# Nine normalisations of a transformer block have their scaling moved from VectorE to ScalarE

## The chip, the cores and the metric

The kernel runs on all 8 cores of one Trainium2 chip, with no traffic between them. Four sequences of 512 rows are split over the cores by halves: each core computes the first stages for a whole sequence (two halves, called c = 0 and 1) and the last stages for its own 256 rows. The metric is device time in microseconds of the slowest core.

## The reference, cut to what matters

Each `_layernorm` below is one of the normalisations that the change touches; `layer_norm` inside the two attentions is applied in other code.

```python
def _layernorm(x, axis=-1, eps=1e-05):
    m = jnp.mean(x, axis=axis, keepdims=True)
    v = jnp.var(x, axis=axis, keepdims=True)
    return (x - m) / jnp.sqrt(v + eps)
...
    x = L0_attn_x
    x = x + 0.5 * _L0_ffn_ref(_layernorm(x, axis=-1), ...)    # 8 experts of 176, top 2
    x = x + _L0_attn_ref(_layernorm(x, axis=-1), ...)         # gated linear attention, a scan
    x = x + 0.5 * _L0_ffn_ref(_layernorm(x, axis=-1), ...)
    x = x + 0.5 * _L1_ffn_ref(_layernorm(x, axis=-1), ...)    # 8 experts of 512, top 2
    x = x + _L1_attn_ref(_layernorm(x, axis=-1), ...)         # spiking attention
    x = x + 0.5 * _L1_ffn_ref(_layernorm(x, axis=-1), ...)
    return x
```

## The kernel before

Rows of x lie on the 128 partitions, a half being two tiles of 128x128 (T = 2, W = 256 columns once turned). The stages are two calls of the small FFN (`up0`, `down0`, steps for both halves: calls 0 to 3) with the scan (`scan.0`, `scan.1`) between them, the large FFN on both halves (`up1`, `down1`, `sum1`: calls 4 and 5), the spiking attention (`fire.0`, `fire.1`, `look`) and the large FFN on the core's own rows (call 6, written `up1.2`, `down1.2`, `sum1.2` in the orders). All experts are computed for all rows; `route` makes the gates.

Every engine runs a list of steps in an order written out by hand or by a planner: `TENSOR_ORDER`, `SCALAR_ORDER`, `VECTOR_ORDER`, `GPSIMD_ORDER`. A word such as `up1.1:3-4` means steps 3 and 4 of `up1` in instance 1. Semaphores make a step wait for what it needs; an engine never passes a waiting step. `idle` steps on TensorE are products of a tile of zeros (`keep_busy`, L413), 3 or 5 at a time, 256 columns each. Some `idle` steps also wait for a named step of VectorE.

There are eleven normalisations, `norm.0` to `norm.10`. In nine of them (not 8 and 9) the chain is: VectorE `stats` (L503, bn_stats, one per tile), VectorE `moments` (two bn_aggr at L456 and one small add of epsilon at L458), GpSimd `rstd` = (var + eps)^-0.5 (L462), VectorE `norm` (L509, two tensor_scalar of 128x128), TensorE turns the two tiles (L561, in `norm.10` L556), ScalarE copies the turned tiles to `xT_hi` or `xT_whole` (L581, in `norm.10` L577), VectorE makes `xT_lo` (L518, L514). `norm.8` and `norm.9` belong to the spiking attention: only `stats`, `moments` and `rstd` are made, and `fire` (L958) uses `rstd` when it adds the bias to q, k and v; TensorE turns x itself (L550). The scan uses the same helper `moments` for its own variance (L877, L456, L458, then POOL `arstd`).

In the attention, after `fire.1`, VectorE makes the spikes (L958, L965, L969, L977), ScalarE squares (L933), GpSimd takes powers (L944); then `look` on TensorE: step 0 is the bias product, 1 `kv early`, 2 and 5 `qT`, 3 and 4 `half late` and `kv late`, 6 `near`, 7 `out`, 8 and 9 the projections. ScalarE copies `qT_own` (L1068), VectorE makes `fired` (L1089), `variance` (L1098), the output spikes (L1103) and x_own (L1109). VectorE's `own.0:1` (L1119) gathers the core's own rows. In the large FFN one expert's output goes from `sum1` on ScalarE (L1325) over TensorE's turn (L1335) to VectorE (L1368); the last expert (`down1` steps 14 and 15) is computed in rows and added by `last1` (L1350) and L1368.

Of the kernel before, what the change touches and what calls it, by code (L numbers as in the profile page):

```python
# [164 lines left out]
def in_order(text):  # L165
# [13 lines left out]
    idle.5:0-3 norm.0:0 idle.5:4-5 route.0:0 up0.0:0-1 idle.5:6-7 up0.0:2-3 route.0:1 norm.1:0 up0.0:4-5 idle.5:8  # L179
    spread0.0:0 route.1:0 up0.0:6-7 down0.0:0-1 up0.0:8 turn.0:0 route.1:1 up0.0:9-10 down0.0:2 up0.1:0 down0.0:3  # L180
    up0.1:1 down0.0:4 up0.1:2 spread0.1:0 down0.0:5 up0.1:3 idle.5:9 up0.1:4 idle.5:10-11 up0.1:5 turn.0:1 down0.1:0
    up0.1:6 norm.2:0 up0.1:7 scan.0:0-1 down0.1:1 scan.0:2 up0.1:8 scan.0:3-4 up0.1:9 scan.0:5-6 up0.1:10 scan.0:7
    down0.1:2-5 scan.0:8-11 idle.0:0 norm.3:0 scan.0:12 idle.6:0 scan.0:13 scan.1:0-1 scan.0:14 scan.1:2-3 scan.0:15
# [5 lines left out]
    down0.3:1 up0.3:9 down0.3:2 up0.3:10 norm.6:0 down0.3:3-5 up1.0:0-1 route.4:0 up1.0:2-3 down1.0:0 up1.0:4-5
    down1.0:1 up1.0:6-7 down1.0:2 sum1.0:0 down1.0:3-4 norm.7:0 up1.0:8-9 down1.0:5 up1.0:10 down1.0:6-7 up1.0:11-12  # L190
    route.5:0 sum1.0:1 down1.0:8-9 up1.0:13-14 down1.0:10 sum1.0:2 up1.0:15 up1.1:0 down1.0:11 sum1.0:3 up1.1:1
    down1.0:12-13 sum1.0:4 up1.1:2-3 down1.0:14 up1.1:4 sum1.0:5 down1.0:15 up1.1:5 down1.1:0-1 sum1.0:6 down1.1:2
    up1.1:6 sum1.0:7 up1.1:7 down1.1:3-4 sum1.1:0 down1.1:5 up1.1:8-9 down1.1:6 up1.1:10 sum1.1:1 down1.1:7 norm.8:0
# [7 lines left out]
    up0.0:5-6 split0.0:4 route.1:0 up0.0:7-8 split1.0:0-1 route.1:1 up0.0:9-10 split1.0:2-3 turn.0:0 up0.1:0-4 rows.0:0
    up0.1:5 turn.0:1 norm.2:0 up0.1:6-7 scan.0:0-3 up0.1:8-9 split1.0:4 scan.0:4 up0.1:10 norm.3:0 scan.0:5 scan.1:0-3
    split1.0:5 scan.1:4 split1.0:6 scan.0:6 split1.0:7 norm.4:0 scan.1:5 up0.2:0-3 route.2:0 up0.2:4 scan.1:6 up0.2:5-6
    route.2:1 up0.2:7-8 split1.0:8 norm.5:0 up0.2:9 split1.0:9 up0.2:10 split1.0:10 up0.3:0-1 route.3:0 up0.3:2-3
    split1.0:11 route.3:1 split1.0:12 up0.3:4-9 split1.0:13-14 up0.3:10 norm.6:0 up1.0:0-3 split1.0:15 up1.0:4-5
    sum1.0:0 up1.0:6 route.4:0 up1.0:7-8 norm.7:0 sum1.0:1-2 up1.0:9-11 sum1.0:3 up1.0:12-15 sum1.0:4-5 up1.1:0-3
    sum1.0:6 route.5:0 sum1.0:7 up1.1:4-6 sum1.1:0 up1.1:7 sum1.1:1-2 up1.1:8-11 sum1.1:3-4 up1.1:12 norm.8:0
    up1.1:13-14 sum1.1:5-6 up1.1:15 fire.0:0-1 norm.9:0 fire.1:0-1 look.0:0-3 norm.10:0 up1.2:0-6 route.6:0 sum1.2:0
# [1444 lines left out]
```

## Time and profile before

| | |
|---|---|
| median of 3 runs | 194.27 us (194.15 to 194.69) |
| the profiled execution | 195.55 us |
| its span, slowest core (7) | 193.8 us |
| spans of the 8 cores | 191.8 to 193.8 us |
| TensorE, matmul | 188.2 us busy, 97% |
| VectorE | 147.8 us, 76% |
| ScalarE | 95.5 us, 49% |
| GpSimd | 77.8 us, 40% |

Busy time is the union of an engine's instructions. TensorE's 209 products of zeros are counted as busy like any other. Line numbers are those of the kernel before.

### The profile page before, as it was taken

The page shows a single profiled execution, that of the slowest core. Times are in us where ns is not written, and L with a number is a line of the kernel's source. Part 1 is how long each engine was busy: PE and PEld are TensorE (multiplying, and loading weights), DVE is VectorE, ACT ScalarE, POOL GpSimd, SP SyncE. Part 2 cuts the span into 40 slices and gives each one's busy share as a digit, 9 for nine tenths or more (in the row PEclk, how much of TensorE's full clock was granted, in tenths as well). Part 3 has the DMA queues.
Part 4 walks back from the last instruction along what each step waited for, and adds up shares of the span by engine and source line. Part 5 has one row for each costly group of instructions (what it writes and reads, how often), then busy time and mean ns, then how long its engine had stood idle before and what let it go on. Part 6 is the DMA issues. An engine that isn't in the chain of part 4 may idle for free.

```text
span 193.8 us, 4360 instructions; the slowest of 8 cores (191.8 to 193.8 us)
## 1 busy us (share of the span) xinstructions
PE 188.2 (97%) x1542; PEld 177.0 (91%) x1542; DVE 147.8 (76%) x460; ACT 95.5 (49%) x265; POOL 77.8 (40%) x94
## 2 busy tenths in 40 slices
PE   7999999999999999999999999999999989999993
PEld 5889998999898999999999999999988777999992
DVE  1288777899698778958979867989878966677853
ACT  3166454640550334552467747657475421676550
POOL 5110496001031056948655854146541611253620
PEclk9999999999999999999999999999999999998999
DMA  5999634000000005342000000000000000000000
GB/s 114 197 323 320 218 110 108 5 0 0 3 2 3 0 7 159 109 110 59 0 0 3 0 0 3 2 2 3 0 0 3 0 0 5 0 0 5 0 0 27
DMA packets 5383, 9.20 MB, mean 47 GB/s; under 512 B 754, under 2 KB 2162, under 8 KB 5362
## 3 DMA queue, kind: packets, MB, share of 16 engines
q1 hardware_dynamic: 5074, 8.83, 16.1%
q8 instruction: 12, 0.20, 0.4%
q10 hardware_dynamic: 288, 0.10, 0.2%
q14 instruction: 9, 0.07, 0.1%
HBM read 8.80 MB, written 0.13 MB: 46 GB/s over the span
## 4 chain that ended last, share of the span: by engine, by line
PE 94%; DVE 2%; issue 1%; POOL 1%; ACT 0%; DVEq 0%; POOLq 0%
PE bank L413 89%; PE bank L1335 3%; PE bank L561 1%; PE bank L628 0%; DVE x_own L1368 0%; POOL rstd L462 0%; ACT gw L1079 0%; DVE x_own L1350 0%; PE bank L556 0%; PE bank L753 0%; PE bank L550 0%; DVE fired L1089 0%; DVE stats L503 0%; PE bank L771 0%; DVE x_own L1109 0%
## 5 line engine op out<-in xcount | busy, mean ns | idle before, releaser
L413 PE MATMUL bank<-xT_hi,w_hi 128*128 128x256 f32 x162 | 48.9, 302 | 0.0
L1267 ACT ACTIVATE hid<-bank,cols 128x256 f32<-128x256 f32 x96 | 38.8, 477 | 18.3 <-PE bank L413 18.2
L413 PE MATMUL bank<-xT_lo,w_hi 128*128 128x256 f32 x162 | 45.3, 280 | 0.0
L413 PE MATMUL bank<-xT_hi,w_lo 128*128 128x256 f32 x162 | 45.3, 280 | 0.0
L1286 POOL TENSOR_TENSOR h_lo<-hid,h_hi 128x512 fp32r<-128x512 f32 x21 | 30.8, 1466 | 35.4 <-DVE h_hi L1276 35.4
L413 PEld LDWEIGHTS bank<-xT_hi,w_hi 128*128 128x128 f32 x162 | 30.7, 190 | 0.2 <-issue 0.2
L413 PEld LDWEIGHTS bank<-xT_hi,w_lo 128*128 128x128 f32 x162 | 30.8, 190 | 0.0
L413 PEld LDWEIGHTS bank<-xT_lo,w_hi 128*128 128x128 f32 x162 | 30.7, 190 | 0.0
L413 PE MATMUL bank<-idle_rows 128*128 128x256 bf16 x209 | 29.2, 292 | 1.2 <-POOL idle_rows L1587 1.1
L1161 ACT ACTIVATE s_buf<-bank 128x256 f32<-128x256 f32 x44 | 16.9, 384 | 25.5 <-PE bank L413 25.3
L1276 DVE CAST h_hi<-hid 128x512 fp32r<-128x512 f32 x44 | 23.3, 539 | 7.2 <-ACT hid L1267 3.8
L1436 POOL TENSOR_TENSOR w_lo<-raw,w_hi 128x256 fp32r<-128x256 f32 x32 | 22.7, 742 | 13.9 <-ACT w_hi L1428 13.8
L413 PE MATMUL bank<-h_hi,w_hi 128*128 128x256 f32 x88 | 26.1, 297 | 0.0
L413 PEld LDWEIGHTS bank<-idle_rows 128*128 128x128 bf16 x209 | 21.2, 105 | 5.4 <-POOL idle_rows L1587 1.1
L1168 DVE TENSOR_TENSOR hid<-bank,s_buf 128x256 f32<-128x256 f32 x44 | 18.4, 422 | 10.0 <-ACT s_buf L1161 9.5
L413 PE MATMUL bank<-h_lo,w_hi 128*128 128x256 f32 x88 | 24.9, 283 | 0.0
L413 PE MATMUL bank<-h_hi,w_lo 128*128 128x256 f32 x88 | 24.8, 282 | 0.0
L413 PE MATMUL bank<-w_down,hid 128*128 128x128 f32 x176 | 22.7, 275 | 0.0
L413 PEld LDWEIGHTS bank<-w_down,hid 128*128 128x128 f32 x176 | 21.4, 191 | 0.6 <-issue 0.5
L462 POOL TENSOR_TENSOR rstd<-mom,small 128x2 f32<-128x2 f32 x11 | 8.2, 747 | 32.0 <-DVE mom L458 32.0
L413 PEld LDWEIGHTS bank<-h_hi,w_lo 128*128 128x128 f32 x88 | 16.9, 192 | 0.1
L413 PEld LDWEIGHTS bank<-h_hi,w_hi 128*128 128x128 f32 x88 | 16.8, 191 | 0.2
(184 smaller groups left out, 332.3 us busy)
## 6 DMA issues: line engine op xcount, KB each, us to landing
raw<-in_w SPq DMA_DIRECT2D x16, 256.0 KB, 2.9
rows<-in_rows SPq DMA_DIRECT2D x1, 836.5 KB, 11.3
gw<-in_w SPq DMA_DIRECT2D x1, 512.0 KB, 8.4
w_down<-in_w SPq DMA_DIRECT2D x1, 448.0 KB, 9.9
gw<-in_w SPq DMA_DIRECT2D x1, 384.0 KB, 7.9
gw<-in_wt SPq DMA_DIRECT2D x1, 320.0 KB, 9.9
x<-in_x SPq DMA_DIRECT2D x2, 128.0 KB, 3.0
gw<-in_w SPq DMA_DIRECT2D x2, 128.0 KB, 4.7
```

Source lines behind the costliest of these rows:

```text
L413: return nc.tensor.matmul(dst, lhsT, rhs, start=start, stop=stop)
L462: return nc.gpsimd.tensor_tensor(dst, mo[:, :, 1], neg_half[:, 0:dst.shape[1]], ALU.pow)
L561: last = nc.tensor.transpose(side(c)[:, cut(t)], rows_[t], ident)
L1161: nc.scalar.activation(s_buf[:, n % 2, :], half_of(UP[n % 2], 0), ACT.Silu).then_inc(f_silu, 1)
L1168: nc.vector.tensor_tensor(half_of(hid[:, G % HIDS, :], t % 2), half_of(UP[n % 2], 1), s_buf[:, n % 2, :], ALU.mult).then_inc(f_hp, 1)
L1267: nc.scalar.activation(half_of(hid[:, G % HIDS, :], k), half_of(UP[G % 2], k), ACT.Silu, bias=cols[:, t:t + 1]).then_inc(m_silu, 1)
L1276: nc.vector.tensor_copy(h_hi[:, G % RING, :], hid[:, G % HIDS, :]).then_inc(m_hi, 1)
L1286: engine.tensor_tensor(h_lo[:, G % RING, :], hid[:, G % HIDS, :], h_hi[:, G % RING, :].bitcast(F32), ALU.subtract).then_inc(done, 1)
L1335: last = nc.tensor.transpose(half_of(SPREAD, 0)[:, cut(t)], y_buf[:, X % 2, cut(t)], ident)
L1436: nc.gpsimd.tensor_tensor(flat(w1_lo, low, low + w), raw1[:, k % W1_RING, part * w * P:(part + 1) * w * P], flat(w1_hi, low, low + w).bitc ...
```

## The change

ScalarE makes xn as rstd times x plus shift, with shift = -mean times rstd computed by a new small VectorE step `shift` (one scalar_tensor_tensor of 128x2); VectorE's two tensor_scalar are gone. Each of the nine `norm` entries of ScalarE gets a step 0 (apply, two Identity activations with a scale and a bias per partition) ahead of the copy, now step 1. Epsilon is no longer added: the statistics tile holds a third triple (count as the other two, mean 0, and 128 times epsilon) beside the two that bn_stats writes, and bn_aggr reads nine values. So L458 is gone for `norm` and for the scan. Three small memsets on GpSimd fill the third triple. The tiles `stats` and `astats` are joined, `shift` is new, a padding tile shrinks so that `s_buf` and what follows up to `scores_sum` keep their addresses. The four orders are new; TensorE, VectorE and GpSimd have the same steps in another sequence, ScalarE the nine more.

```diff
-NORM_STEPS = [("stats", T), ("moments", T + 1), ("norm", T), ("split", 1)]
-FIRE_NORM_STEPS = [("stats", T), ("moments", T + 1)]
+NORM_STEPS = [("stats", T), ("moments", T), ("shift", 1), ("split", 1)]
+FIRE_NORM_STEPS = [("stats", T), ("moments", T)]
...
-    idle.6:7 idle.0:8 idle.6:8-9 spread0.2:0 norm.5:0 up0.2:9-10 route.3:0 down0.2:0 up0.3:0-1 down0.2:1 up0.3:2
...
-    scan.1:9-11 norm.4:0 idle.0:4 idle.6:4 scan.1:12-13 up0.2:0 route.2:0 scan.1:14 up0.2:1-2 scan.1:15 up0.2:3
...
+    idle.6:3 idle.0:4 scan.1:11 idle.6:4 norm.4:0 idle.0:5 scan.1:12-13 route.2:0 idle.6:5 up0.2:0-1 scan.1:14 idle.0:6
...
-    down1.1:13 up1.1:15 sum1.1:6 down1.1:14-15 norm.9:0 fire.1:0-1 look.0:0 idle.1:0-1 idle.2:0-4 look.0:1-9 idle.3:0-4
-    idle.4:0-1 norm.10:0 idle.4:2 up1.2:0-1 route.6:0 up1.2:2-3 down1.2:0 up1.2:4-5 down1.2:1-2 up1.2:6-7 down1.2:3
...
-    sum1.2:3 up1.2:14 down1.2:11 up1.2:15 sum1.2:4 down1.2:12-13 sum1.2:5 down1.2:14 sum1.2:6 down1.2:15""")
...
+    norm.9:0 fire.1:0-1 idle.1:0-1 idle.2:0-2 look.0:0-7 idle.2:3 look.0:8-9 idle.2:4 idle.3:0-4 idle.4:0-1 norm.10:0
...
+    up1.2:14 sum1.2:4 down1.2:12-13 sum1.2:5 up1.2:15 sum1.2:6 down1.2:14-15""")
 SCALAR_ORDER = in_order("""
-    split0.0:0 norm.0:0 route.0:0 up0.0:0-1 split0.0:1-2 up0.0:2-3 route.0:1 norm.1:0 onehot.0:0 up0.0:4 split0.0:3
...
-    up1.2:7-8 sum1.2:1 up1.2:9-10 sum1.2:2 up1.2:11-12 sum1.2:3-4 up1.2:13 sum1.2:5 up1.2:14 sum1.2:6 up1.2:15""")
+    norm.0:0-1 norm.1:0 split0.0:0 route.0:0 split0.0:1 up0.0:0 norm.1:1 up0.0:1-2 route.0:1 onehot.0:0 up0.0:3-5
...
+    norm.10:0-1 up1.2:0-5 sum1.2:0 route.6:0 up1.2:6-8 sum1.2:1 up1.2:9-10 sum1.2:2-3 up1.2:11-13 sum1.2:4 up1.2:14
+    sum1.2:5-6 up1.2:15""")
 VECTOR_ORDER = in_order("""
...
-    down1.1:18-20 sum1.1:4 fire.0:0-1 sum1.1:5 fire.0:2-4 sum1.1:6 last1.1:1 sum1.1:7 norm.9:0-1 fire.0:5 fire.1:0-1
-    fire.0:6 fire.1:2-6 look.0:0-1 own.0:1 rows.0:3 look.0:2-5 norm.10:0-3 down1.2:0-2 route.6:0-3 down1.2:3 down1.2:5
...
+    sum1.1:1-2 own.0:0 down1.1:15-17 last1.1:0 sum1.1:3 down1.1:18-20 fire.0:0-2 sum1.1:4 fire.0:3-4 sum1.1:5 fire.0:5
+    sum1.1:6 last1.1:1 sum1.1:7 norm.9:0-1 fire.0:6 fire.1:0 own.0:1 fire.1:1-6 look.0:0-5 norm.10:0-3 down1.2:0-1
...
 GPSIMD_ORDER = in_order("""
...
-    out.0:6 norm.7:0 down1.0:0-3 split1.0:30-31 down1.0:4-6 down1.1:0-4 norm.8:0 down1.1:5-6 fire.0:0 norm.9:0 fire.0:1
-    fire.1:0-1 norm.10:0 down1.2:0-6""")
...
+    norm.8:0 down1.1:4-6 fire.0:0-1 out.0:6 norm.9:0 fire.1:0-1 norm.10:0 down1.2:0-6""")
...
-        stats = sb("stats", [P, HALVES, T, 6])
+        both_stats = sb("both_stats", [P, 2, HALVES, T, 9])
+        stats, astats = both_stats[:, 0], both_stats[:, 1]
...
+        shift = sb("shift", [P, HALVES, T])
...
-        sb("to_line_of_hidden", [P, 64])
+        sb("to_line_of_s_buf", [P, 8])
...
-        def moments(dve, s, base, st, mo, eps, n):
+        def moments(dve, s, base, st, mo, n):
...
                 nc.vector.bn_aggr(mo[:, q, :], st[:, q, :]).then_inc(s, 1)
-            dve.wait_ge(s, base + 2 * n)
-            nc.vector.tensor_scalar(mo[:, 0:n, 1], mo[:, 0:n, 1], eps, None, ALU.add).then_inc(s, 1)
...
-                moments(dve, done, before, stats[:, c], mom[:, c], EPS, T)
-            elif step == "norm":
+                if n < HALVES:
+                    dve.wait_ge(set_up, 11)
+                moments(dve, done, before, stats[:, c], mom[:, c], T)
+            elif step == "shift":
                 dve.wait_ge(norms[c]["gpsimd"], n // HALVES + 1)
-                for t in range(T):
-                    nc.vector.tensor_scalar(xn[:, c, t, :], src[:, t, :], mom[:, c, t, 0:1], rstd[:, c, t:t + 1],
-                                            ALU.subtract, ALU.mult).then_inc(done, 1)
+                nc.vector.scalar_tensor_tensor(out=shift[:, c, :], in0=mom[:, c, :, 0], scalar=-1.0, in1=rstd[:, c, :],
+                                               op0=ALU.mult, op1=ALU.mult).then_inc(done, 1)
...
+            if k == 0:
+                src = norm_source(n)[0]
+                act.wait_ge(norms[c]["vector"], norm_before(n) + NORM_V["shift"])
+                for t in range(T):
+                    nc.scalar.activation(xn[:, c, t, :], src[:, t, :], ACT.Identity, scale=rstd[:, c, t:t + 1],
+                                         bias=shift[:, c, t:t + 1]).then_inc(norms[c]["applied"], 1)
+                return
...
+            nc.gpsimd.memset(both_stats[:, :, :, :, 6:8], 0.0).then_inc(set_up, 1)
+            nc.gpsimd.memset(stats[:, :, :, 8:9], P * EPS).then_inc(set_up, 1)
+            nc.gpsimd.memset(astats[:, :, :, 8:9], P * 4 * EPS).then_inc(set_up, 1)
```

## Rows read from the trace of the kernel before

**Rows 1.** The page, part 1: busy us, share of the span, instructions of each engine.
```profile
PE 188.2 (97%) x1542; PEld 177.0 (91%) x1542; DVE 147.8 (76%) x460; ACT 95.5 (49%) x265; POOL 77.8 (40%) x94
```

**Rows 2.** Busy time by stage of core 7: columns PE, PEld, DVE, ACT, POOL, clock, DMA.
```profile
17.00:62.00 45.00, 45.00 (x370) 41.90 (x369) 37.00 (x116) 19.96 (x54) 13.05 (x15) 1.00 0.21 66
62.00:149.20 87.20, 87.20 (x749) 85.58 (x748) 71.62 (x215) 48.50 (x132) 45.43 (x51) 1.00 0.09 26
149.20:164.50 15.30, 14.04 (x120) 10.84 (x119) 11.87 (x43) 4.43 (x24) 5.07 (x6) 1.00 0.01 2
164.50:190.40 25.90, 25.90 (x217) 25.69 (x216) 18.28 (x49) 15.63 (x40) 10.19 (x7) 0.96 0.00 1
```

**Rows 3.** The chain that ended last: start us, us, what.
```profile
150.47 7.47 PE bank L413 x62
...
162.09 0.18 DVE mom L458
...
162.34 0.71 POOL rstd L462
...
163.07 0.36 DVE xn L509
...
163.47 0.58 PE bank L556 x2
```

**Rows 4.** Timeline of the attention, 150 to 159 us: start, duration, engine, line.
```profile
150.99 0.77 POOL L462 TENSOR_TENSOR rstd<-mom,small 128x2 f32<-128x2 f32 x1 [1.07 <-DVE mom L458]
...
152.41 3.81 PEld L413 LDWEIGHTS bank<-idle_rows 128*128 128x128 bf16 x35
...
153.59 2.06 POOL L944 TENSOR_TENSOR arstd<-square_sum,half 128x3 f32<-128x3 f32 x2 [1.01 <-ACT gw L933]
...
154.85 1.78 DVE L977 SCALAR_TENSOR_TENSOR spk<-rows,arstd,gw 128x128 bf16<-128x128 f32 x6
...
156.89 0.27 PE L413 MATMUL bank<-ident_own,spk 128*128 128x128 bf16 x2
...
157.54 0.38 PE L413 MATMUL bank<-qT_own,heads_kv 128*128 128x256 f32 x1
...
158.50 0.84 PE L413 MATMUL bank<-out_w,fired 128*128 128x128 bf16 x12 [0.58 <-DVE fired L1089]
```

**Rows 5.** ScalarE's groups by line and shape: count, busy us, mean ns of one.
```profile
L1267 ACT ACTIVATE hid<-bank,cols 128x256 f32<-128x256 f32 x96 | 38.8, 477 | 18.3 <-PE bank L413 18.2
L1161 ACT ACTIVATE s_buf<-bank 128x256 f32<-128x256 f32 x44 | 16.9, 384 | 25.5 <-PE bank L413 25.3
...
L801 ACT ACTIVATE gw<-gw 128x128 f32<-128x128 f32 x2 | 0.6, 310 | 0.0
```

**Rows 6.** Timeline of the tail, 189 to 191.5 us.
```profile
189.40 1.16 PE L413 MATMUL bank<-raw,hid 128*128 128x128 f32 x8
189.50 0.61 DVE L1368 SCALAR_TENSOR_TENSOR x_own<-bank,gate_of,x_own 128x128 f32<-128x128 f32 x2 [0.53 <-PE bank L1335]
190.14 0.62 DVE L1350 SCALAR_TENSOR_TENSOR x_own<-rows,last_gate,x_own 128x128 f32<-128x128 f32 x2
190.86 0.61 DVE L1368 SCALAR_TENSOR_TENSOR x_own<-bank,last_gate,x_own 128x128 f32<-128x128 f32 x2
```

**Rows 7.** Timeline of VectorE's scaling and TensorE's turns in norm.2 and norm.4.
```profile
33.53 0.60 DVE L509 TENSOR_SCALAR xn<-x,mom,rstd 128x128 f32<-128x128 f32 x2
...
34.69 0.38 PE L561 MATMUL bank<-consts,xn 128*128 128x128 f32 x2
...
60.30 0.60 DVE L509 TENSOR_SCALAR xn<-x,mom,rstd 128x128 f32<-128x128 f32 x2
...
61.96 0.42 PE L561 MATMUL bank<-consts,xn 128*128 128x128 f32 x2
...
62.91 0.42 DVE L518 TENSOR_TENSOR xT_lo<-bank,xT_hi 128x256 fp32r<-128x256 f32 x1
...
63.73 0.19 PEld L413 LDWEIGHTS bank<-xT_hi,w_hi 128*128 128x128 f32 x1
```

More of the change, by code:

```diff
@@ L152 @@
         ["stats", "moments"], ["bias 0", "bias 1", "square 1", "scaled 0", "scaled 1"],
-        ["fire", "squares", "variance", "spikes", "add"], ["stats", "moments", "norm"], [""] * IDLE_EARLY, [""] * IDLE_FREE]
+        ["fire", "squares", "variance", "spikes", "add"], ["stats", "moments", "shift"], [""] * IDLE_EARLY, [""] * IDLE_FREE]
 W1_PIECES, W1_RING = 2 * E, 4
@@ L178 @@
 TENSOR_ORDER = in_order("""
[L179 to L183, printed above, removed]
@@ L189 @@
[L189 to L193, printed above, removed]
@@ L199 @@
-SCALAR_ORDER = in_order("""
-    split0.0:0 norm.0:0 route.0:0 up0.0:0-1 split0.0:1-2 up0.0:2-3 route.0:1 norm.1:0 onehot.0:0 up0.0:4 split0.0:3
[L201 to L208, printed above, removed]
-    up1.2:7-8 sum1.2:1 up1.2:9-10 sum1.2:2 up1.2:11-12 sum1.2:3-4 up1.2:13 sum1.2:5 up1.2:14 sum1.2:6 up1.2:15""")
@@ new lines @@
+    idle.5:0-4 norm.0:0 idle.5:5 route.0:0 up0.0:0 idle.5:6 norm.1:0 up0.0:1-2 idle.5:7 route.0:1 up0.0:3-4 route.1:0
+    up0.0:5-6 idle.5:8 spread0.0:0 up0.0:7 turn.0:0 up0.0:8-9 down0.0:0-2 up0.0:10 idle.5:9 route.1:1 up0.1:0-1
+    down0.0:3 idle.5:10 spread0.1:0 up0.1:2-3 down0.0:4-5 idle.5:11 up0.1:4 turn.0:1 up0.1:5-6 down0.1:0 norm.2:0
+    up0.1:7 scan.0:0-1 down0.1:1 up0.1:8 scan.0:2 up0.1:9-10 scan.0:3-4 down0.1:2 scan.0:5-6 down0.1:3 scan.0:7
+    down0.1:4-5 scan.0:8-10 idle.0:0 idle.6:0 norm.3:0 scan.0:11 scan.1:0 scan.0:12-13 scan.1:1-2 scan.0:14 scan.1:3
@@ new lines @@
+    idle.0:1 scan.0:15 scan.1:4-5 idle.6:1 scan.0:16 scan.1:6-7 idle.0:2 idle.6:2 scan.0:17 scan.1:8-10 idle.0:3
+    idle.6:3 idle.0:4 scan.1:11 idle.6:4 norm.4:0 idle.0:5 scan.1:12-13 route.2:0 idle.6:5 up0.2:0-1 scan.1:14 idle.0:6
+    up0.2:2-3 route.2:1 scan.1:15 idle.6:6 up0.2:4-5 scan.1:16 idle.0:7 up0.2:6 scan.1:17 idle.6:7 up0.2:7-8 idle.0:8
+    idle.6:8-9 spread0.2:0 up0.2:9-10 norm.5:0 down0.2:0 up0.3:0 route.3:0 down0.2:1-2 up0.3:1-2 down0.2:3 up0.3:3-4
+    down0.2:4 route.3:1 up0.3:5-6 down0.2:5 spread0.3:0 up0.3:7-8 down0.3:0-1 up0.3:9-10 down0.3:2-3 norm.6:0 down0.3:4
@@ new lines @@
+    up1.0:0-1 route.4:0 down0.3:5 up1.0:2-3 down1.0:0 up1.0:4 down1.0:1 up1.0:5-6 down1.0:2-3 up1.0:7-8 down1.0:4
+    up1.0:9 down1.0:5 norm.7:0 sum1.0:0 up1.0:10 down1.0:6-7 up1.0:11-12 sum1.0:1 down1.0:8-9 sum1.0:2 up1.0:13-14
+    route.5:0 sum1.0:3 down1.0:10 up1.0:15 up1.1:0 down1.0:11 sum1.0:4 down1.0:12-13 up1.1:1 down1.0:14 up1.1:2
+    sum1.0:5 down1.0:15 up1.1:3-4 sum1.0:6 down1.1:0-1 sum1.0:7 up1.1:5 down1.1:2 up1.1:6-7 norm.8:0 down1.1:3-4
+    up1.1:8 down1.1:5 sum1.1:0 up1.1:9 down1.1:6 sum1.1:1 up1.1:10-11 down1.1:7 sum1.1:2 down1.1:8-9 up1.1:12-13
@@ new lines @@
+    sum1.1:3 down1.1:10 fire.0:0-1 sum1.1:4 down1.1:11-12 up1.1:14 down1.1:13 sum1.1:5 up1.1:15 sum1.1:6 down1.1:14-15
+    norm.9:0 fire.1:0-1 idle.1:0-1 idle.2:0-2 look.0:0-7 idle.2:3 look.0:8-9 idle.2:4 idle.3:0-4 idle.4:0-1 norm.10:0
+    idle.4:2 up1.2:0-1 route.6:0 up1.2:2-3 down1.2:0 up1.2:4-5 down1.2:1-3 up1.2:6-7 down1.2:4 up1.2:8 sum1.2:0 up1.2:9
+    down1.2:5-6 up1.2:10 sum1.2:1 down1.2:7 up1.2:11 down1.2:8 up1.2:12-13 sum1.2:2 down1.2:9-10 sum1.2:3 down1.2:11
+    up1.2:14 sum1.2:4 down1.2:12-13 sum1.2:5 up1.2:15 sum1.2:6 down1.2:14-15""")
@@ L232 @@
 GPSIMD_ORDER = in_order("""
-    turn.0:0 norm.0:0 norm.1:0 split1.0:0 split0.0:0 split1.0:1-3 split0.0:1 split1.0:4-7 norm.2:0 norm.3:0 scan.0:0
-    split1.0:8 norm.4:0 scan.1:0 split1.0:9-13 norm.5:0 out.0:0-1 split1.0:14-25 out.0:2-5 norm.6:0 split1.0:26-29
-    out.0:6 norm.7:0 down1.0:0-3 split1.0:30-31 down1.0:4-6 down1.1:0-4 norm.8:0 down1.1:5-6 fire.0:0 norm.9:0 fire.0:1
-    fire.1:0-1 norm.10:0 down1.2:0-6""")
+    turn.0:0 norm.0:0 norm.1:0 split0.0:0-1 split1.0:0-2 norm.2:0 split1.0:3-11 norm.3:0 split1.0:12 scan.0:0 norm.4:0
@@ L239, in macaron @@
+    scan.1:0 split1.0:13-14 norm.5:0 split1.0:15-22 out.0:0-1 split1.0:23-25 norm.6:0 split1.0:26 out.0:2-4 split1.0:27
+    down1.0:0 norm.7:0 down1.0:1 split1.0:28 down1.0:2-4 split1.0:29-30 out.0:5 split1.0:31 down1.0:5-6 down1.1:0-3
+    norm.8:0 down1.1:4-6 fire.0:0-1 out.0:6 norm.9:0 fire.1:0-1 norm.10:0 down1.2:0-6""")
 def macaron(nc, a, out):
@@ L396, in steps_done @@
             return {e: sem(f"{name}_by_{e}") for e in engines}
-        norms = [steps_done(f"norm{c}", ("tensor", "scalar", "vector", "gpsimd")) for c in range(HALVES)]
+        norms = [steps_done(f"norm{c}", ("tensor", "applied", "scalar", "vector", "gpsimd")) for c in range(HALVES)]
         routes = [steps_done(f"route{c}", ("tensor", "scalar", "vector", "gpsimd")) for c in range(HALVES)]
```

65 lines of the change are left out of this document (34 added, 31 removed).

## The prediction

> **What bounds the kernel now.** I read the page first: TensorE is busy for 188.2 of 193.8 us, and no other engine above 76% [rows 1]. A share over the whole span hides where the slack is, so the busy times by stage come second [rows 2]. From 17 to 149.2 us and from 164.5 to 190.4 us TensorE is busy all the time; only the attention (149.2 to 164.5) leaves it 1.26 us idle, and the tail is VectorE's. "Busy" includes products of zeros, but their number is fixed: in the diff every TensorE step of before stands once in the new order. So in the body TensorE's time is its work, and a faster VectorE step there buys nothing; it can only lose, if a new wait opens. What can be won lies where one engine waits for another: the attention with norm.9 and norm.10, and the tail. For these I read the chain of waits [rows 3] and the timelines [rows 4, 6]. The sum is made on the profiled execution, 195.55 us with a span of 193.8; the 1.75 us around the span stay. It lies 1.28 us above the median of 194.27, to which I carry the difference over. One measurement can tell 0.3%, 0.58 us, from no change.
>
> **Epsilon in the aggregate.** L458 takes 0.17 to 0.18 us, and its hop some 0.02 more [rows 3]. It stands on a path that ends something in two places, norm.9 and norm.10. Reading nine values in place of six could cost an aggregate 0 to 0.05 us (six values cost less than L458's whole 0.18 each, so the fixed part rules); I take 0. In the other seven norms and in the scan the 0.20 us are off the path. The three memsets run before x has landed and cost nothing; if they were late, norm.0 has over a microsecond of products of zeros ahead of its turn.
>
> **norm.9 to `out`.** The bias step of `fire.1` needs rstd, whose power runs from 150.99 for 0.77 us [rows 4]; 0.20 us earlier it stays the last thing the step waits for. From there the chain is bias, three squares, two powers (to 155.65), three spikes (to 156.63): all move by -0.20, to 156.43. VectorE now does `own.0:1` between the two bias steps (0.47 us, one tile of 128x256 with two sources). That is hidden by ScalarE's three squares of the first tile, some 0.9 us; without that cover it would cost up to 0.4 us. GpSimd's power for fire.0 and its `out.0:6` stand ahead of norm.9 now; fire.0 itself is some 1.5 us earlier on TensorE, so both are done; if not, up to 1.2 us are lost, since GpSimd would hold norm.9.
>
> TensorE comes late in before: it runs 35 products of zeros in 3.81 us, 0.109 each [rows 4], and reaches the last `qT` at 156.89 though the spikes end at 156.63. Ten of them now stand behind `out`, so it arrives 1.09 us earlier and waits. `qT` then follows the spikes by 0.05, at 156.48, and its copy, not `near`, decides `out`: 0.06 for the second product, 0.22 for its result, 0.28 for the copy and 0.08 of hops, 157.12 against 157.54. **Gain at `out` 0.42** (0.20 and 0.22; bounds 0 and 0.5). The five products of zeros behind `out` take 0.55 us; from `out`'s own 0.22 to the projections at 158.50 there are 0.74 us, so they fit.
>
> **norm.10.** This is the part that speaks against the change. Before: L458, power 0.71, first scaling 0.36, turn [rows 3]. After: L458 goes (-0.20), `shift` comes (+0.18, as another small step, and +0.04 for one more hop), and ScalarE scales. The nearest ScalarE row from SBUF with 128x128, with constants, is 310 ns; a bias per partition makes 477 of 384 ns on 128x256 [rows 5], so 93 ns for an operand per partition. Two of them: 0.31 + 0.19 = 0.50 us, an estimate; the ends are 0.31 and 0.50, and I take 0.50, since both operands are of the kind that the row prices. The second tile counts, as TensorE's first real product needs both. VectorE's pair takes 0.60, an overlap of 0.08 on two of 0.34 [rows 7]; ScalarE's would take 2 x 0.50 - 0.10 = 0.90, so +0.30. Sum: -0.20 + 0.22 + 0.30 = **+0.32** (bounds -0.1 and +0.45). Turn, copies and `xT_lo` are as before. At `up1.2:0` 0.42 - 0.32 = **0.10 us** remain.
>
> The Trainium skill, "ScalarE: Activation LUTs", section "What ACT_TABLE_LOAD costs", says the same in its own measure: each per-partition pointer operand adds about 93 ns. The trace agrees for the bias; no row shows two. Its section "Rules for kernel authors" says that adds and multiplies belong on VectorE. By that rule norm.10's chain loses, and the sum would be the one above with the upper bound. Identity already runs here with the other functions under one table load, so no reload comes in.
>
> **Tail.** Before, `sum1.2:6` is turned just ahead of the last eight products. They end at 190.56 (189.40 + 1.16), but VectorE is still at L1350 and begins the last sum at 190.86 [rows 6]. Now both `down1.2:14-15` stand behind that turn, 0.9 us earlier against the end, so the last sum begins 0.03 after the products: **-0.27**. TensorE itself waited about 0.2 us for the silu of `up1.2:15`, queued behind `sum1.2:6` on ScalarE; that goes. In its place the turn of `sum1.2:6` waits for VectorE's sum 5: turn to sum 0.42, sum 0.61 [rows 6], hop 0.05, 1.08 in all, against 0.22 + 0.70 of TensorE's work: +0.15. Net -0.05. **Tail -0.32** (bounds 0 and -0.5).
>
> **Body.** Each norm's chain grows by 0.32 us, as above. The new order of each engine must cover it. Before, scaling ends at 34.13 and the turn is at 34.69 in norm.2, the smallest margin; in norm.4 it is 60.90 against 61.96 [rows 7]. 0.56 covers 0.32, so I take 0 for the start of a turn. One place is tight: `route.2:0` follows norm.4's turn more closely. It needs xT_lo, which before was ready 1.37 us after the turn (61.96 to 62.91 + 0.42) [rows 7]. The new order has between them the turn (0.22), five products (0.55) and two scan steps (0.5 to 0.68, from 63.05 to 63.73): 1.27 to 1.45. **+0.10** (0 to 0.2). VectorE loses 18 scalings of 0.34 for nine small steps, which frees it and, as TensorE never waited for it there, gives nothing. ScalarE takes some 8 us more on 95.5 and stays under 55%.
>
> **Sum:** -0.10 - 0.32 + 0.10 = -0.32 us, 195.55 to 195.2 for the profiled execution, and 194.27 to **193.9 us**, its own range 193.4 to 194.3.
>
> **Rivals.**
> - *Cheap operands, no new wait (faster).* If the apply costs what constants cost, 0.31 with a pair in 0.55, norm.10 gives -0.03 in place of +0.32, and norm.4's wait goes: -0.32 - 0.35 - 0.10 = -0.8, 193.5 us. For it: VectorE shows no such surcharge for its two per-partition operands. Against it: 477 against 384 [rows 5].
> - *Applies queue on ScalarE and TensorE starves in the body (slower).* The place is `SCALAR_ORDER` from norm.2 to norm.7: an apply cannot pass the activation ahead of it, and in the large FFN that is a pair of silus of 0.48 each [rows 5]. The margin of 0.56 less 0.32 is 0.24; from a queue of more than 0.24 us on, TensorE waits. One pair ahead of an apply costs about 0.6 us there; two such norms give +1.2, so 194.27 - 0.32 + 1.2 = 195.2 us. Against it: margins of 0.56 and 1.06 where I looked, and ScalarE half idle. For it: all four orders were made anew on assumed costs, and TensorE has no idle time in the body to lose.
> - *Nothing arrives (no change).* The spikes are bound by VectorE's own queue (fire.0's spikes stand before the bias step now) and `sum1.2:6` loses more to sum 5 than it gains: attention 0 + 0.32 loss, tail -0.27: 194.3 us, to 194.7 with a small wait in the body.
> - *The apply does not leave VectorE's path.* `shift` still waits for GpSimd on VectorE; where other VectorE work queues ahead of it, the chain is as long as before. That is inside the ranges above.
>
> **How the numbers follow.** Forecast 0.45, cheap operands 0.20, starved body 0.22, nothing 0.13. Of the forecast's range about 0.13 lies below 193.69 (faster by over 0.3%), so faster is 0.20 + 0.13 = 0.33; slower (above 194.85) is 0.22; same is 0.45. The range of 193.2 to 195.2 leaves out half of the starved cases and a quarter of the fast ones, 0.16, and some 0.04 of accidents.
>
> **What would show it.** In the changed profile: L458 gone and the power of norm.9 0.2 us sooner after bn_aggr; the apply near 0.50 us (0.31 makes the first rival true); `out` within 0.7 us of the last spike, not 0.91; TensorE's turn in norm.10 some 0.3 us later after its statistics; the last sum directly behind the last product. Busy times by stage with TensorE under 100% between 17 and 149 us would make the slower rival true. I am wrong in kind if the body's length changes by over 0.3 us, or if a gap opens in GpSimd's queue ahead of norm.9.

## The result and the profile after

| | before | after |
|---|---|---|
| median | 194.31 us (194.15 to 194.69) | 196.05 us (195.95 to 196.21) |
| ratio | | 1.0083, interval 1.0066 to 1.01 |
| the profiled execution, its span | 195.55, 193.8 | 196.04, 194.2 |

The kernel is slower by 1.7 us; the forecast was 193.9, and 196.05 lies outside its range. In the profiled execution of before, cores 4 to 7 had a lower clock in the last stage [rows 2: 0.96], so what lies behind `up1.2:0` is compared on cores 0 to 3.

The page of after, part 1, against [rows 1]:

```profile
PE 188.7 (97%) x1542; PEld 175.8 (91%) x1542; DVE 144.3 (74%) x438; ACT 103.6 (53%) x283; POOL 76.8 (40%) x97
```

Busy time by stage of core 6, against [rows 2] (same columns):

```profile
17.00:62.00 45.00, 44.97 (x366) 41.35 (x365) 36.42 (x104) 23.19 (x59) 15.69 (x19) 1.00 0.25 75
62.00:149.20 87.20, 87.17 (x748) 84.98 (x747) 69.19 (x207) 51.98 (x141) 43.51 (x49) 1.00 0.07 19
149.20:164.50 15.30, 14.12 (x120) 10.93 (x119) 11.17 (x39) 4.47 (x21) 3.21 (x4) 1.00 0.01 2
164.50:190.40 25.90, 25.71 (x217) 24.99 (x217) 19.59 (x50) 16.38 (x43) 10.16 (x7) 1.00 0.00 1
```

VectorE has 3.5 us less, ScalarE 8.1 more, as the change says. TensorE still shows hardly any idle time from 17 to 149 us (0.06 in both stages together), yet it does fewer products there than before (1114 for 1119). "Busy" does not see this loss: a product is drawn 0.28 us long and begins 0.11 behind the one ahead of it, so a wait below 0.17 leaves no gap. I therefore read the loss from start to start: each TensorE instruction from its own start to the next one's, median of the eight cores (of cores 0 to 3 behind `up1.2:0`), the same steps in every kernel. A wait is so charged to the product ahead of it.

| us | before | after | arithmetic alone (e5) | orders alone (e3) |
|---|---|---|---|---|
| start to turn of norm.9 | 148.92 | 150.90 | 150.32 | 153.70 |
| norm.9 to `out` | 7.77 | 7.06 | 7.77 | 7.27 |
| `out` to `up1.2:0` | 6.98 | 7.25 | 7.25 | 6.98 |
| `up1.2:0` to the last product | 25.04 | 25.54 | 25.07 | 25.50 |
| last product to the end | 3.47 | 3.21 | 3.48 | 3.22 |

From norm.9 on the kernel gains 0.2 us (43.26 to 43.07 on cores 0 to 3). What is lost lies ahead of it. The same sums by stage, as differences from before (without the products of zeros and without norm.0, where the moment at which TensorE's products speed up differs by up to 1 us from core to core):

| us | after | e5 | e3 | e9 |
|---|---|---|---|---|
| small FFN, calls 0 to 3 | +0.39 | +0.27 | +1.27 | +0.41 |
| turns of norm.1 to norm.8 | +0.24 | +0.38 | +1.44 | +0.24 |
| scan | +0.33 | -0.01 | +0.33 | +0.33 |
| call 4 | +0.66 | +0.69 | +0.99 | +0.48 |
| call 5 and fire | +0.51 | -0.02 | +0.55 | -0.18 |
| sum | +2.1 | +1.3 | +4.6 | +1.3 |

Where the stages meet, the split hangs on this way of charging. Charged to the product that waited, the scan of after has -0.04 and calls 0 to 3 +0.65; the totals from start to norm.9 stay.

The largest single piece is 0.67 us ahead of the turn of norm.9 (in the table under call 5), which waited 1.0 us for VectorE. The chain of waits of after, start, us, what:

```profile
147.47 0.34 DVE x L1377
147.81 0.06 DVE spk L986
147.87 0.49 issue
...
148.41 0.42 issue
148.82 0.60 DVE spk L986 x2
149.42 0.53 DVE x L1377 x2
...
149.98 0.63 DVE x L1359 x2
...
150.70 0.36 DVE x L1377
...
151.10 0.34 PE bank L552
```

And the timelines of VectorE and GpSimd there:

```profile
147.73 1.70 DVE L986 SCALAR_TENSOR_TENSOR spk<-rows,arstd,gw 128x128 bf16<-128x128 f32 x3
149.35 0.59 DVE L1377 SCALAR_TENSOR_TENSOR x<-bank,gate_of,x 128x128 f32<-128x128 f32 x2
...
147.60 1.15 POOL L1408 TENSOR_TENSOR out_w<-out_whole,out_w 128x512 bf16<-128x512 f32 x1
```

Three spikes take 1.70 us here, 0.84 to 0.88 elsewhere. VectorE has nothing to wait for by its semaphores ("issue"), but GpSimd's `out.0:6` runs from 147.60 to 148.75, and VectorE goes on behind it. Grouping every VectorE instruction of the eight cores of after by whether it began while a wide GpSimd instruction (0.4 us or longer, its powers of 2 or 3 values left out) was running, with more than 0.1 us of it left, gives a sharp line:

| VectorE, median ns (count) | alone | begun beside GpSimd |
|---|---|---|
| h_hi, L1285, from SBUF | 419 (296) | 996 (56) |
| spikes, L986, from SBUF | 345 (88) | 1274 (8) |
| shift, L511, from SBUF | 160 (56) | 518 (16: eight near 345, eight near 695) |
| lean, L673, from SBUF | 161 (32) | 990 (24) |
| x, L1377, one operand in PSUM | 342 (104) | 344 (136) |
| hid, L1177, one operand in PSUM | 424 (221) | 417 (131) |
| bn_aggr, L459 | 193 (144) | 195 (32) |

What counts is not SBUF alone: bn_aggr reads SBUF too, and so does bn_stats (L504: 279 alone, 278 beside), and neither is held up. Beside the powers (L463, L953) nothing is slower: 40 spikes take 345.

The Trainium skill, "SBUF — State Buffer", section "SBUF: two separate sides", says that VectorE and GpSimd share one pair of ports as an exclusive lock, and that a VectorE instruction with two SBUF inputs, or in a two-port mode, has to wait while GpSimd holds it. The rows agree: the waits end with GpSimd's instruction, and an operand in PSUM escapes them. They differ in one thing: the powers, which read SBUF too, hold nothing up.

Such delays are not new with the change. Summed over VectorE (what an instruction took beyond the fastest quarter of its group, where that is over 0.06 us), they are 8.1 us per core in before, 10.5 in after and 13.2 in e3, so most of them lie where TensorE does not wait for VectorE. What counts is where one falls.

The chain of norm.10 in after, against [rows 3]:

```profile
162.47 0.24 DVE mom L459 x2
...
162.77 0.71 POOL rstd L463
...
163.50 0.17 DVE shift L511
...
163.70 0.89 ACT xn L580 x2
164.59 0.04 issue
164.63 0.33 PE bank L558
```

ScalarE's group by form, against [rows 5]: count, busy us, mean ns, and what its idle time waited for:

```profile
L580 ACT ACTIVATE xn<-x,shift,rstd 128x128 f32<-128x128 f32 x16 | 7.0, 485 | 14.0 <-DVE shift L511 14.0
```

The apply takes 485 ns, 0.50 was estimated; the pair 0.89 for 0.90. For 14.0 us ScalarE stands idle ahead of the apply until `shift` comes. Most of this is no queue that could hurt the large FFN: on core 6 it is 2.7 at the start (norm.0), 5.0 and 5.5 in the scan (norm.3, norm.4) and 0.8 in norm.5 and norm.7 together. The attention and the tail, against [rows 4] and [rows 6]:

```profile
153.19 2.89 PE L416 MATMUL bank<-idle_rows 128*128 128x256 bf16 x25
...
155.68 1.77 DVE L986 SCALAR_TENSOR_TENSOR spk<-rows,arstd,gw 128x128 bf16<-128x128 f32 x6
...
157.51 0.28 PE L416 MATMUL bank<-ident_own,spk 128*128 128x128 bf16 x2
...
158.17 0.38 PE L416 MATMUL bank<-qT_own,heads_kv 128*128 128x256 f32 x1
...
189.02 0.20 PEld L1344 LDWEIGHTS bank<-consts,y_buf 128*128 128x128 f32 x2 [0.20 <-DVE x_own L1377]
...
189.30 1.95 PE L416 MATMUL bank<-raw,hid 128*128 128x128 f32 x16
...
191.29 0.61 DVE L1377 SCALAR_TENSOR_TENSOR x_own<-bank,last_gate,x_own 128x128 f32<-128x128 f32 x2 [0.53 <-PE bank L416]
```

`qT` now begins 0.06 behind the last spike (157.45), and `out` 0.72. The last sum begins 0.04 behind the last product (191.25). Ahead of it the turn of `sum1.2:6` waits for VectorE's sum 5.

### The profile page after: what moved, and what is told of

It is laid out like the page before. It is cut to its first block, busy times and chain, and to the rows that moved or that the text cites. A ratio compares the mean times of both kernels' runs of the same rounds, so it can differ in the third digit from the quotient of the medians.

```text
span 194.2 us, 4361 instructions; the slowest of 8 cores (193.2 to 194.2 us)
## 1 busy us (share of the span) xinstructions
PE 188.7 (97%) x1542; PEld 175.8 (91%) x1542; DVE 144.3 (74%) x438; ACT 103.6 (53%) x283; POOL 76.8 (40%) x97
## 4 chain that ended last, share of the span: by engine, by line
PE 91%; DVE 3%; issue 2%; POOL 1%; ACT 1%; DVEq 0%; POOLq 0%
PE bank L416 86%; PE bank L1344 3%; PE bank L563 1%; POOL h_lo L1295 1%; DVE x L1377 1%; DVE h_hi L1285 0%; ACT xn L580 0%; PE bank L637 0%; PE bank L762 0%; POOL rstd L463 0%; DVE spk L986 0%; ACT gw L1088 0%; DVE x L1359 0%; PE bank L552 0%; ACT hid L1276 0%
## 5 line engine op out<-in xcount | busy, mean ns | idle before, releaser
L416 PE MATMUL bank<-xT_hi,w_hi 128*128 128x256 f32 x162 | 48.0, 297 | 0.0
L1295 POOL TENSOR_TENSOR h_lo<-hid,h_hi 128x512 fp32r<-128x512 f32 x21 | 28.8, 1371 | 34.8 <-DVE h_hi L1285 34.8
L416 PE MATMUL bank<-idle_rows 128*128 128x256 bf16 x209 | 29.7, 291 | 1.1 <-POOL idle_rows L1596 1.1
L1445 POOL TENSOR_TENSOR w_lo<-raw,w_hi 128x256 fp32r<-128x256 f32 x32 | 23.7, 766 | 11.1 <-ACT w_hi L1437 11.0
L1285 DVE CAST h_hi<-hid 128x512 fp32r<-128x512 f32 x44 | 21.6, 504 | 6.6 <-ACT hid L1276 4.5
L1177 DVE TENSOR_TENSOR hid<-bank,s_buf 128x256 f32<-128x256 f32 x44 | 18.1, 420 | 10.5 <-ACT s_buf L1170 10.0
L463 POOL TENSOR_TENSOR rstd<-mom,small 128x2 f32<-128x2 f32 x11 | 7.9, 720 | 24.4 <-DVE mom L459 24.3
L1295 DVE TENSOR_TENSOR h_lo<-hid,h_hi 128x512 fp32r<-128x512 f32 x23 | 17.1, 747 | 0.4
```

Source lines behind the costliest of these rows:

```text
L416: return nc.tensor.matmul(dst, lhsT, rhs, start=start, stop=stop)
L463: return nc.gpsimd.tensor_tensor(dst, mo[:, :, 1], neg_half[:, 0:dst.shape[1]], ALU.pow)
L1177: nc.vector.tensor_tensor(half_of(hid[:, G % HIDS, :], t % 2), half_of(UP[n % 2], 1), s_buf[:, n % 2, :], ALU.mult).then_inc(f_hp, 1)
L1285: nc.vector.tensor_copy(h_hi[:, G % RING, :], hid[:, G % HIDS, :]).then_inc(m_hi, 1)
L1295: engine.tensor_tensor(h_lo[:, G % RING, :], hid[:, G % HIDS, :], h_hi[:, G % RING, :].bitcast(F32), ALU.subtract).then_inc(done, 1)
L1445: nc.gpsimd.tensor_tensor(flat(w1_lo, low, low + w), raw1[:, k % W1_RING, part * w * P:(part + 1) * w * P], flat(w1_hi, low, low + w).bitc ...
```

## The experiments

Each ratio is to the kernel before on the same chip. The first question was whether the orders or the arithmetic lose the time.

**Orders alone (e3).** VectorE scales and adds epsilon as before, all four orders are the new ones.

```diff
-    norm.0:0-1 norm.1:0 split0.0:0 route.0:0 split0.0:1 up0.0:0 norm.1:1
+    norm.0:0 split0.0:0 route.0:0 split0.0:1 up0.0:0 norm.1:0
...
```

> The arithmetic of the kernel before (VectorE adds epsilon and applies the normalisation) under the new orders; ScalarE's order loses the nine applies. Theory O (the new orders lose the time): 195.7 to 196.2, with the slow spikes of fire.0, the same wait at the turn of norm.9 and the same small waits between 10 and 35 us. Theory M (the new arithmetic loses it): 194.3 to 194.8.

Measured: 198.5 us, ratio 1.0201 (1.0179 to 1.0222). This is far above what either theory gave: the new orders carry 4.6 us ahead of norm.9 with the old arithmetic and 2.1 with the new. At norm.2 the timelines of VectorE and GpSimd show why:

```profile
34.47 1.44 DVE L510 TENSOR_SCALAR xn<-x,mom,rstd 128x128 f32<-128x128 f32 x2 [0.31 <-POOL rstd L463]
...
34.41 1.43 POOL L1437 TENSOR_TENSOR w_lo<-raw,w_hi 128x256 fp32r<-128x256 f32 x2
```

A wide GpSimd step stands directly behind the power, so the scaling that waits for the power meets it: 1.44 us for the pair, 0.60 in [rows 7]. In after the same step meets the shift (0.69 us for 0.16), and the apply on ScalarE is free of it. In e3 the scalings of norm.3 (0.74 for one of the two) and norm.5 (0.41 and 0.77) are held up as well.

**Arithmetic alone (e5, e10).** The old orders, and ScalarE's applies where VectorE's scaling had begun in the trace of before; e10 moves one of them. With every apply directly ahead of its copy instead (e2), the four orders wait for one another in a circle and none can go on, so that order has no time.

```diff
-    up1.0:0-3 split1.0:15 up1.0:4-5 sum1.0:0 up1.0:6 route.4:0 up1.0:7-8 norm.7:0
+    up1.0:0-1 norm.7:0 up1.0:2-3 split1.0:15 up1.0:4-5 sum1.0:0 up1.0:6 route.4:0 up1.0:7-8 norm.7:1
...
-    up1.0:0-1 norm.7:0 up1.0:2-3 split1.0:15
+    up1.0:0-3 norm.7:0 split1.0:15
```

> All of the new arithmetic (epsilon in the aggregate, shift, the apply on ScalarE) under TensorE's, VectorE's and GpSimd's orders of the kernel before; in ScalarE's order each apply stands where VectorE began its scaling in the trace of before. Theory O (the new orders lose the time): the longer chain of 0.2 to 0.3 us is covered in the body and costs 0.1 to 0.2 in norm.10, less the 0.19 that epsilon gave there in the run of epsilon alone: ratio to before 0.999 to 1.003, 194.2 to 194.9. Theory M (the apply on ScalarE loses the time, by its length or by queueing): TensorE waits at several turns between norm.2 and norm.7, ratio 1.006 or more.

> The new arithmetic under the old orders as before, but norm.7's apply two pairs of silus later in ScalarE's order. In the run with it ahead of up1.0:2 ScalarE stood idle for 0.64 us until shift came at 100.6, and TensorE lost 0.63 at down1.0:0 and some 0.3 in the steps behind it. Theory (head-of-line blocking on ScalarE by a step whose operand comes late): the 0.6 to 0.9 us go, span 0.6 to 0.9 less, ratio to before 1.005 or below. Rival (the apply's own 0.9 us is what ScalarE lacks in call 4): the stall moves to the next silus or to norm.7's turn, 0 to 0.2 us.

Measured: e5 196.1 us, ratio 1.0092 (1.0071 to 1.0113); e10 196.12 us, 1.0079 (1.006 to 1.0098). So theory M holds here, though TensorE does not wait at several turns between norm.2 and norm.7 as it expected: the 1.3 us ahead of norm.9 are 0.38 behind the turn of norm.1, 0.69 in call 4 and small pieces. Together with e3 this answers the first question with both: the new arithmetic loses under the old orders too, and the new orders lose with the old arithmetic too, even more than with the new. ScalarE, VectorE and GpSimd of e5 at norm.7:

```profile
99.06 1.56 ACT L1276 ACTIVATE hid<-bank,cols 128x256 f32<-128x256 f32 x4 [2.15 <-PE bank L416]
101.27 0.88 ACT L580 ACTIVATE xn<-x,shift,rstd 128x128 f32<-128x128 f32 x2 [0.65 <-DVE shift L511]
102.06 1.18 ACT L1276 ACTIVATE hid<-bank,cols 128x256 f32<-128x256 f32 x3
...
100.39 0.69 DVE L1295 TENSOR_TENSOR h_lo<-hid,h_hi 128x512 fp32r<-128x512 f32 x1
...
101.09 0.15 DVE L511 SCALAR_TENSOR_TENSOR shift<-mom,rstd 128x2 f32<-128x2 f32 x1
...
99.81 0.69 POOL L463 TENSOR_TENSOR rstd<-mom,small 128x2 f32<-128x2 f32 x1
```

The power is there at 100.50, the shift stands behind `h_lo` on VectorE until 101.09, and the silus stand behind the apply on ScalarE: two in-order queues in a row, and TensorE stops for 0.63 between `down1.0:0` and `up1.0:4`, until a silu ends. Moved behind two pairs of silus, the apply cost nothing there, but 0.43 came back behind `down1.0:1`; of the 0.6 to 0.9 us expected 0.18 was left in call 4 (+0.69 to +0.51). So the rival of e10 held: a late operand opens the wait, and the apply's own 0.89 us, which VectorE had carried, are what ScalarE then lacks. The chain of waits of e10 shows it: from the silus to TensorE's next product (`up1.0:6`) it runs over the apply without an idle moment of ScalarE.

```profile
101.58 0.84 ACT hid L1276 x2
102.43 0.49 ACT xn L580 x2
...
103.07 0.64 ACT w_hi L1437
103.71 0.74 ACT hid L1276 x2
...
104.49 1.59 PE bank L416 x11
```

**GpSimd's out.0:6 (e1, e6, e7, e9).** The changed kernel with one subtraction of GpSimd elsewhere.

e1:

```diff
-    split1.0:29-30 out.0:5 split1.0:31
+    split1.0:29-30 out.0:5-6 split1.0:31
...
-    fire.0:0-1 out.0:6 norm.9:0
+    fire.0:0-1 norm.9:0
```

e6, and e7 with the lower pair too:

```diff
-    split1.0:31 down1.0:5-6 down1.1:0-3
+    split1.0:31 down1.0:5-6 out.0:6 down1.1:0-3
...
-    down1.2:1-3 up1.2:6-7 down1.2:4
+    down1.2:1-2 up1.2:6-7 down1.2:3-4
```

e9:

```diff
-    out.0:0-1 split1.0:23-25 norm.6:0 split1.0:26 out.0:2-4 split1.0:27
-    down1.0:0 norm.7:0 down1.0:1 split1.0:28
+    out.0:0-1 split1.0:23 out.0:2-3 split1.0:24-25 norm.6:0 split1.0:26 out.0:4-6
+    down1.0:0 norm.7:0 down1.0:1 split1.0:27-28
```

> The changed kernel, with GpSimd's step out.0:6 (one subtraction of 128x512) moved from behind the powers of fire.0 to right behind out.0:5, ahead of call 5. Theory P (GpSimd slows VectorE): the three spikes of fire.0, which took 1.70 us beside that subtraction, take 0.88 as in the kernel before; the last sum of call 5 and the turn of norm.9 come 0.6 to 0.7 us sooner, the kernel goes from 196.05 to 195.4. Rival Q (VectorE's queue is just too long there, the spikes only show it): the spikes stay near 1.7 us or the last sum waits for something else, 196.0.

> The changed kernel with out.0:6 on GpSimd between down1.0:6 and down1.1:0, where GpSimd was idle for 4.6 us (121.6 to 126.2). In the run with out.0:6 right behind out.0:5 the turn of norm.9 gained 0.67 us, but 0.9 us were lost at up1.1:0 and down1.0:11, since GpSimd was 1.2 us late with split1.0:31 and the h_lo behind it. Theory P (the port that VectorE and GpSimd share, and only where out.0:6 stood): the 0.67 stays and the 0.9 is not lost, ratio to before 1.005, 0.7 us less than the changed kernel. Rival: another GpSimd step moves beside the spikes, or VectorE's work at 121 to 123 is slowed instead: less than 0.3 us gained.

> As the kernel with out.0:6 in GpSimd's gap, and TensorE's down1.2:3 again behind up1.2:6-7, as in the kernel before. Theory: the new wait of 0.28 us ahead of down1.2:3 (GpSimd's h_lo lands 1.7 us after h_hi) goes: 0.3 us less than without this edit. Rival: the wait only moves to the next product that needs this h_lo chain: 0 to 0.1 us.

> The changed kernel with all seven out steps of GpSimd done by 100 us: out.0:2-3 into its gap at 89.8, out.0:5-6 behind out.0:4 ahead of call 4's first h_lo, and split1.0:27 behind that h_lo. Theory P (a VectorE instruction with all operands in SBUF waits until GpSimd's instruction ends; the trace of the changed kernel shows 0.42 going to 1.00 us for h_hi and 0.34 to 1.27 for the spikes): what counts is whether a place has no such VectorE work. From 96 to 99 VectorE works on PSUM operands or is idle, so the 0.67 us of norm.9 is gained and not given back, and the stalls of 0.2 and 0.2 ahead of down1.0:11 and :12 may go with out.0:5: 0.6 to 1.0 us less than the changed kernel, ratio to before 1.004 to 1.006. Rival (VectorE and GpSimd are the real bound of calls 4 to 6, so any wait that is removed comes back further on): as in the two runs before, less than 0.3 us, ratio 1.008 or more.

| | median, us | ratio | turn of norm.9 | elsewhere |
|---|---|---|---|---|
| after | 196.05 | 1.0083 (1.0066 to 1.01) | | |
| e1 | 196.8 | 1.0106 (1.0082 to 1.0131) | -0.67 | +0.93, `up1.1:0` to `down1.0:12` |
| e6 | 196.38 | 1.01 (1.0086 to 1.0115) | -0.67 | +0.63 behind `up1.1:1` |
| e7 | 196.21 | 1.009 (1.0077 to 1.0103) | -0.66 | +0.68 there; `down1.2:3` -0.39, `sum1.2:1` +0.34 |
| e9 | 195.45 | 1.0045 (1.003 to 1.0061) | -0.67 | `down1.0:11` -0.19 |

The 0.67 us came at norm.9 each time, so its cause is shown. The totals that e1 and e6 expected (195.4 us, ratio 1.005) did not come: their ratios are not below that of after. A GpSimd step that nobody waits for is still not free: in a gap of 4.6 us on GpSimd (e6) it met an `h_hi`, and VectorE is what TensorE waits for in that place. VectorE and GpSimd of e6:

```profile
121.67 1.20 DVE L1285 CAST h_hi<-hid 128x512 fp32r<-128x512 f32 x1
122.90 0.69 DVE L1295 TENSOR_TENSOR h_lo<-hid,h_hi 128x512 fp32r<-128x512 f32 x1
...
121.41 1.17 POOL L1408 TENSOR_TENSOR out_w<-out_whole,out_w 128x512 bf16<-128x512 f32 x1
```

and VectorE of after in that place:

```profile
121.83 0.42 DVE L1285 CAST h_hi<-hid 128x512 fp32r<-128x512 f32 x1
```

In e1 it also delayed the `h_lo` behind it. Only e9, where all of it runs while VectorE reads PSUM or is idle, keeps the gain: 0.6 us by the medians and 0.7 by the ratios, in the lower part of the 0.6 to 1.0 expected. VectorE there:

```profile
146.86 0.87 DVE L986 SCALAR_TENSOR_TENSOR spk<-rows,arstd,gw 128x128 bf16<-128x128 f32 x3
```

e7 says the same of the wait that after had opened at `down1.2:3`: taken away there, 0.34 of 0.39 stood again at `sum1.2:1`. The 0.3 us that it expected did not come; the rival (the wait only moves) held.

**The parts that the prediction priced (e4, e11, e8).** The kernel before, with epsilon in the aggregate (e4); with ten products of zeros behind `out` too (e11); with the new order of the last steps too (e8).

e11 and e8, the upper pair; e8 alone, the lower:

```diff
-    norm.9:0 fire.1:0-1 look.0:0 idle.1:0-1 idle.2:0-4 look.0:1-9 idle.3:0-4
+    norm.9:0 fire.1:0-1 idle.1:0-1 idle.2:0-2 look.0:0-7 idle.2:3 look.0:8-9 idle.2:4 idle.3:0-4
...
-    up1.2:14 down1.2:11 up1.2:15 sum1.2:4 down1.2:12-13 sum1.2:5 down1.2:14 sum1.2:6 down1.2:15
+    down1.2:11 up1.2:14 sum1.2:4 down1.2:12-13 sum1.2:5 up1.2:15 sum1.2:6 down1.2:14-15
```

> The kernel before with epsilon as a third triple of the aggregate and nothing else: L458 gone for all norms and the scan, orders as before, VectorE still applies. By the prediction's steps: 0.20 us less in norm.10; at the out product TensorE's 35 products of zeros end last, so the 0.20 of norm.9 are not seen: 194.3 to 194.1. Rival: bn_aggr over nine values costs as much as L458 did (its rows in the changed kernel are up to 0.02 us longer each), 194.3, or the waits elsewhere shift: 194.3.

> The kernel before with epsilon in the aggregate and the ten products of zeros behind the out product; call 6 in the old order. The run that had the new tail as well gained 0.42 at the out product and 0.19 in norm.10; its tail gained 0.27 behind the last product and lost 0.2 ahead of it. Theory (the tail edit is worth 0.05 to 0.1): ratio to before 0.9985 to 0.999, the mean span 0.1 above that run's. Rival (the tail edit is the gain, and what comes in at the out product is lost in norm.10): 1.000.

> The kernel before with three parts of the change alone: epsilon in the aggregate, ten products of zeros of the attention behind the out product (the looks in the new order), and TensorE's new order of the last six steps of call 6. VectorE still applies the normalisation, all else as before. By the prediction's terms: out -0.42, norm.10 -0.20, tail -0.32, so 0.9 us less than before, ratio 0.995. Rival: these gains are TensorE's only on paper, because the next wait takes them (norm.10's chain has nothing to do with out; VectorE's sum 5 ends the tail): ratio 0.998 to 1.000.

| | ratio | norm.9 to `out` | `out` to `up1.2:0` | to the last product | to the end |
|---|---|---|---|---|---|
| before | 1 | 7.77 | 6.98 | 25.04 | 3.47 |
| e4 | 0.9995 (0.9976 to 1.0015) | 7.77 | 6.79 | 25.07 | 3.47 |
| e11 | 0.9981 (0.9966 to 0.9997) | 7.35 | 6.91 | 25.15 | 3.47 |
| e8 | 0.9984 (0.9973 to 0.9994) | 7.35 | 6.91 | 25.22 | 3.20 |

Epsilon gives 0.19 in norm.10 and nothing at `out`; its ratio cannot be told from 1. With epsilon in, moving the products of zeros gives exactly the 0.42 at `out`, and 0.12 of it is lost again on the way to `up1.2:0`. The tail edit gives 0.27 behind the last product and takes 0.07 to 0.18 ahead of it; e8's ratio is not below e11's, so its worth stays open between 0 and 0.2 us. e8 expected 0.9 us in all (ratio 0.995); it brought 0.3, which is the rival's range. e11 and e8 are the fastest kernels here: 194.26 and 194.12 us, 0.3 to 0.4 below before by their ratios, whose intervals end only just below 1 (0.9997 and 0.9994).

## Why the prediction was wrong

**Body: wrong, and it decides the case.** The prediction took +0.10 us for everything ahead of norm.9, from margins that it had read in the old order [rows 7], and from "in the body TensorE's time is its work". The runs show +2.1 us. The one wait that it priced, `route.2:0` behind norm.4, does not show in after: there `xT_lo` is ready at 64.76 and `route.2:0` starts at 64.93. The reasons for putting nothing elsewhere failed, all three. First, margins of the old order say nothing on a new one. Second, that TensorE shows no gap was read as slack on VectorE's side, but VectorE and GpSimd feed it just in time: one `h_hi` of 1.20 us in place of 0.42 cost TensorE 0.63 (e6), and 0.34 of the 0.39 taken away in e7 came back close by. Third, "a faster VectorE step there buys nothing" is wrong under the new orders: with VectorE's scaling they are 2.3 us slower still (ratios 1.0201 for e3, 1.0083 for after). By the sign that the prediction set itself (a change of the body by over 0.3 us) it is wrong in kind.

**GpSimd ahead of norm.9: the right place, the wrong mechanism.** The prediction looked for `out.0:6` to hold up the power of norm.9 ("up to 1.2 us are lost") and took it as done in time. It was: the power waited for VectorE, not for GpSimd.

```profile
152.14 0.71 POOL L463 TENSOR_TENSOR rstd<-mom,small 128x2 f32<-128x2 f32 x1 [3.38 <-DVE mom L459]
```

The loss of 0.67 us came from the spikes beside `out.0:6`, since each engine was costed by its own queue and never by what runs on the other at that moment.

**The slower rival (195.2).** Its sign was right and its mechanism exists: under the old orders (e5, e10) silus stand behind a waiting apply. In after itself ScalarE waits for `shift` 0.6 us at norm.5 and 0.2 at norm.7, but no run removes those waits alone, so how much of the +2.1 is of this kind is open. Of +2.1 the place of the out steps is shown (0.86, e9). 0.33 are charged to the scan under every set of new orders (e3, e9) and to none of old ones (e5), so they come with the orders; what waits there is not shown. The other 0.9 us are pieces of mostly under 0.2 each, whose causes stay open.

**norm.9 to `out`: right in mechanism, its size short.** Expected -0.42; e8 has exactly that, after -0.71. Counted from norm.9's turn the last spike ends 0.22 sooner in e8 than in before (6.64 for 6.86), and `qT` follows it by 0.06, as the prediction had it. e3, in which L458 is still there, has -0.50, so in after the new orders of all engines give 0.50 and L458 the other 0.21. In e8, where only TensorE's order is new, nothing of L458 is seen beyond the forecast.

**norm.10: right.** Expected +0.32 for the chain. `out` to `up1.2:0` grew by 0.27, in after and e5 alike. Of its terms: epsilon -0.19 for -0.20 (e4), so shift and apply +0.46 for +0.52; the operands cost what the bias row priced, 485 ns. The Trainium skill, "ScalarE: Activation LUTs", section "What ACT_TABLE_LOAD costs", has about 93 ns for each pointer operand, which fits (310 plus 2 x 93 is 496). The rival of cheap operands is dead.

**Tail: its second term wrong.** Behind the last product -0.26 for -0.27. Ahead of it the prediction set -0.20 (silu) against +0.15 (sum 5), net -0.05. Measured net +0.07 (against e11) to +0.18 (against before) in e8: against e11 +0.25 stands at `up1.2:15`, ahead of the turn that waits for sum 5, and the rest gives back 0.18. In after `up1.2:0` to the last product is +0.50: 0.39 stand at `down1.2:3`, whose place in the new order the prediction did not look at.

**The sum** from norm.9 on: -0.19 measured, -0.42 expected; ahead of it +2.0 in the profiled executions (+2.1 without norm.0 and the products of zeros), against +0.10.
